# One core: the root of the graph layer's variance moved from VectorE to ScalarE and GpSimd, with its neighbours in the order rearranged

## The chip, the core and the metric

The kernel runs on one core of one Trainium2 chip. The metric is device microseconds of one execution; several runs of the same program are taken and their median counts.

## The reference, cut to what matters

Four graph layers follow each other, each added to the running node features `x` (5000 nodes, 128 features; the kernel pads to 5120). The change touches the second one, which aggregates neighbours, normalises the result per node, and feeds it to a selective state-space scan (Mamba):

```python
h = jnp.maximum(_layernorm(x, axis=-1), 0.0)
x = x + _L1_gnn_ref(h, adj, ...)

def _L1_gnn_ref(x, adj, gcn_w, gcn_b, ln_g, ln_b, ...):
    h = jax.nn.relu(adj @ x @ gcn_w + gcn_b)
    mu = h.mean(-1, keepdims=True)
    var = h.var(-1, keepdims=True)
    h = (h - mu) * lax.rsqrt(var + EPS) * ln_g + ln_b
    return _mamba(h, ...)

def _mamba(h, ...):        # L = 5000 steps, 256 channels, 16 states
    xc, z = h @ w_in
    u = silu(causal_conv4(xc) + conv_b)
    dt, B, C = softplus(u @ .. @ w_dt + b_dt), u @ .., u @ ..
    hst = exp(dt * A) * hst + dt * B * u     # step by step over the nodes
    y = (hst @ C + u * D_skip) * silu(z)
    return y @ w_out
```

`rsqrt(var + EPS)` is what moves. It is made as `exp(-0.5 * ln(var + EPS))` followed by one Newton step.

## The kernel before, in words

The nodes are cut into ten chunks of 512 (`NB` = 10, four tiles of 128). The function `mamba` runs chunk by chunk, with a hand-written order on each engine; engines meet only through semaphores, and each engine takes its instructions strictly in the order written. `chunks` writes chunk 0, then a loop over pairs of chunks, then three chunks after it. In a chunk there are 16 states (`ST`), and for each state n:

- GpSimd makes `bx` = dt·u·B for state n (`times_b`, L777, 128x1024). It runs up to four states ahead (`LAG` = 4): it may write slot n only when VectorE has finished the scans of state n-4.
- ScalarE makes `da` = exp(dt·A) (L951, 128x512), one for each half of the channels; the chunk's 32 of them are counted u = 0 to 31. There are three buffers, so number u waits for scan u-3.
- VectorE runs two scans (`scans`, L993, 128x512 each), and multiplies the states with C (`times_c`, L1001, 128x1024) for 12 of the 16 states; GpSimd does the other four (L787).
- TensorE spreads a row of C over the partitions (`spread_c`, L1135) ahead of each product on VectorE, and adds each product into the output bank (`add_one`, L1151).

Besides the current chunk c, each engine works on the *front* of chunk c+1 (aggregated nodes, normalisation, convolution, projections, step size) and the *back* of chunk c-1 (gate, transposes, output projection). The front is one long chain through a single PSUM bank, `misc`: users take it in a fixed sequence, each waiting until the one before has emptied it. In order: GCN (node projection), YT0 and YT1 (the two transposed halves of the output of c-1), T_H (the normalised nodes transposed, L1086), U0 and U1 (convolution, L1100), OUT (output of c-1), Z0, PROJ, DT0 and DT1 (step size), C_ROWS, Z1.

The normalisation lies early in that chain. ScalarE fetches the node block (`take_nodes`, L828, at u = 4); VectorE takes mean and variance at state 1 (`gcn_stats`, L1020 to L1026, the last adding EPS); ScalarE makes the logarithm and exponential at u = 8 (`var_root`); VectorE makes the Newton step and the shift at state 3 (`refine_root`, L1031 to L1039, five instructions on 128x4); ScalarE normalises at u = 10 (`normalize`, L833) and then empties YT1 at u = 11; TensorE transposes at state 4; ScalarE copies the result to `h_t` at u = 13 (L844); TensorE convolves it at states 5 and 6; ScalarE takes the halves `us` at u = 16 and 18 and runs the SiLUs with two table loads right after the second (`silus`); softplus ends at u = 27, then GpSimd makes the step size (`step_size`), on which the next chunk's `bx` and `da` rest. At state 8 VectorE adds the output of c-1 to `x` (`add_out`, L1013).

TensorE also aggregates the neighbours of chunk c+2: 80 products of 128x512 (L1174) per chunk, dealt out over the 16 states by the table `FILL`:

```python
FILL = (2, 14, 4, 4, 8, 0, 0, 6, 2, 4, 8, 4, 12, 8, 4, 0)
```

Of the kernel before, what the change touches and what calls it, by code (L numbers as in the profile page):

```python
# [597 lines left out]
def mamba(nc, m, a, weights, tag, fused):  # L598


    with ExitStack() as ctx:
# [22 lines left out]
        state = sb("state", [P, UN])  # L624
# [14 lines left out]
        var_ready, y0_ready, ln_step, hn_ready = sem("var_ready"), sem("y0_ready"), sem("ln_step"), sem("hn_ready")  # L639
# [162 lines left out]
        def _(act):  # L802
# [176 lines left out]
        def _(dve):  # L979
# [35 lines left out]
            def gcn_stats(f):  # L1015

                n = 13 * f
# [7 lines left out]
                dve.wait_ge(ln_step, n + 8)  # L1025
                dve.tensor_scalar(var[:, :], mv[:, :, 1], LN_EPS, None, ALU.add).then_inc(var_ready, 1)  # L1026

            def refine_root(f):
                n = 13 * f + 8
                dve.wait_ge(y0_ready, 2 * f + 2)  # L1030
                dve.tensor_tensor(tmp[:, :], y0[:, :], y0[:, :], ALU.mult).then_inc(ln_step, 1)  # L1031
                dve.wait_ge(ln_step, n + 1)
                dve.tensor_tensor(tmp[:, :], tmp[:, :], var[:, :], ALU.mult).then_inc(ln_step, 1)
                dve.wait_ge(ln_step, n + 2)
                dve.tensor_scalar(tmp[:, :], tmp[:, :], -0.5, 1.5, ALU.mult, ALU.add).then_inc(ln_step, 1)
                dve.wait_ge(ln_step, n + 3)
                dve.tensor_tensor(rstd[:, :], tmp[:, :], y0[:, :], ALU.mult).then_inc(ln_step, 1)
                dve.wait_ge(ln_step, n + 4)
# [909 lines left out]
```

## Time and profile before

| | us |
|---|---|
| median of 3 runs | 1542.04 (1538.02 to 1542.77) |
| the profiled execution, whole | 1538.48 |
| its span in the trace | 1536.5 |
| VectorE busy in the span | 1154.1 (75%) |
| TensorE matmul busy | 1094.8 (71%) |
| ScalarE busy | 787.2 (51%) |
| GpSimd busy | 631.7 (41%) |

The scan stage runs from 553.7 us (first scan) to 1204 us. Before it lie the first layer and the normalisation, after it the third and fourth layer; the change leaves their code as it is. The profile names engines PE (TensorE matmul), PEld (its weight load), DVE (VectorE), ACT (ScalarE), POOL (GpSimd) and SP (the queue that issues most DMAs). A figure in brackets behind a timeline row is how long the engine sat idle before it, and what ended that. One line can stand for several instructions.

### The profile page before, as it was taken

Reading aid. Unit: us, or ns where it says so; the run is one execution under the profiler, and the core shown is the slowest. Engines: PE = TensorE matmul, PEld = TensorE weight load, DVE = VectorE, ACT = ScalarE, POOL = GpSimd, SP = SyncE. Lnnn points to the kernel's source line nnn. Section 1 sums busy time; section 2 is a strip of 40 time slices with the busy share of each in tenths; the row PEclk is TensorE's granted clock in tenths of the full one; section 3 lists DMA queues with packets and bytes.
Section 4 is the critical chain, followed back from the end, with each engine's and each line's share of the span. In section 5 each row is a group of like instructions: output and inputs, shape, how many; then the busy total and the mean of one; then the engine's idle time right before and its main releaser. Section 6 shows DMA issues by size and latency. Waiting matters only on the chain. (4 is left out here: it accounts for less than half of the span.)

```text
span 1536.5 us, 22196 instructions
## 1 busy us (share of the span) xinstructions
PE 1094.8 (71%) x6856; PEld 729.8 (47%) x6904; DVE 1154.1 (75%) x1582; ACT 787.2 (51%) x1310; POOL 631.7 (41%) x307
## 2 busy tenths in 40 slices
PE   0467667777673979898887979889676350099995
PEld 0243333444341435565555656555545250088884
DVE  5788888899886158989989899998989646613323
ACT  3755555545554356575565756657574253123333
POOL 4011111111110067887867878777879041300000
PEclk9998998998986989999999999999897665599998
DMA  8488888998872262342524324152221000145551
GB/s 259 151 324 322 317 320 314 342 336 316 324 263 86 69 217 92 123 140 69 181 77 150 117 98 149 63 175 81 69 84 55 4 1 0 68 145 165 155 171 49
DMA packets 63301, 247.45 MB, mean 161 GB/s; under 512 B 8072, under 2 KB 8720, under 8 KB 50256
## 3 DMA queue, kind: packets, MB, share of 16 engines
q1 hardware_dynamic: 47392, 217.87, 42.2%
q10 hardware_dynamic: 15840, 28.84, 4.9%
q8 instruction: 21, 0.34, 0.1%
q14 instruction: 48, 0.39, 0.1%
HBM read 217.19 MB, written 29.49 MB: 161 GB/s over the span
## 5 line engine op out<-in xcount | busy, mean ns | idle before, releaser
L993 DVE TENSOR_TENSOR_SCAN agg<-ps,state_fast,bx_fast 128x512 f32<-128x512 f32 x320 | 390.1, 1267 | 61.4 <-POOL bx_fast L777 34.2
L777 POOL TENSOR_TENSOR bx_fast<-dtu_fast,bbc_fast 128x1024 f32<-128x1024 f32 x160 | 374.6, 2360 | 103.2 <-DVE agg L993 100.1
L951 ACT ACTIVATE ps<-dts_fast,decay_fast 128x512 f32<-128x512 f32 x320 | 217.0, 686 | 127.8 <-DVE agg L993 115.5
L257 ACT ACTIVATE sign_out<-adj 128x2048 bf16<-128x2048 uint32 x100 | 191.0, 1910 | 150.5 <-DVE bits L281 150.3
L290 DVE TENSOR_TENSOR masked<-bits,ps 128x1024 bf16<-128x1024 fp8e4 x200 | 235.6, 1218 | 24.1 <-DVE bits L281 20.1
L328 PE MATMUL ps<-h_halves,masked 128*128 128x257 f16 x1600 | 232.1, 292 | 11.0 <-DVE masked L290 10.2
L454 PE MATMUL ps<-h_halves,bits_l 128*128 128x257 f16 x1600 | 178.1, 274 | 70.8 <-DMA bits_l<-adj_compact 70.8
L1174 PE MATMUL ps<-bits_fast,h_halves 128*128 128x512 fp8e4 x800 | 200.4, 392 | 24.6 <-DVE h_halves L159 24.1
L454 PEld LDWEIGHTS ps<-h_halves,bits_l 128*128 128x128 fp8e4 x1600 | 156.5, 98 | 92.3 <-issue 71.0
L316 PE MATMUL ps<-y_block,yt 16*128 16x512 bf16 x400 | 82.5, 417 | 164.6 <-DVE masked L290 90.1
L328 PEld LDWEIGHTS ps<-h_halves,masked 128*128 128x128 bf16 x1600 | 148.4, 103 | 87.1 <-issue 42.7
L1151 PE MATMUL ps<-ident,ps_fast 128*128 128x128 f32 x1280 | 178.9, 294 | 7.0 <-DVE ps_fast L1001 5.7
L1151 PEld LDWEIGHTS ps<-ident,ps_fast 128*128 128x128 f32 x1280 | 165.1, 153 | 23.9 <-issue 7.0
L1001 DVE TENSOR_TENSOR ps_fast<-agg,ps 128x1024 f32<-128x1024 f32 x120 | 144.1, 1201 | 9.6 <-remote 7.3
L1174 PEld LDWEIGHTS ps<-bits_fast,h_halves 128*128 128x128 f16 x800 | 77.7, 101 | 130.6 <-issue 39.2
L281 DVE TENSOR_SCALAR bits<-adj 128x2048 fp8e4<-128x2048 f32 x100 | 128.4, 1284 | 4.3 <-issue 3.9
L316 PEld LDWEIGHTS ps<-y_block,yt 16*128 16x128 bf16 x400 | 19.1, 92 | 215.7 <-DVE masked L290 126.1
L351 POOL TENSOR_SCALAR h_block<-h_block 128x512 f32<-128x512 f32 x10 | 21.4, 2142 | 238.1 <-DMA h_block<-in_L_gnn_h 238.1
L787 POOL TENSOR_TENSOR ps_fast<-agg,cbc_fast 128x1024 f32<-128x1024 f32 x40 | 94.5, 2363 | 0.0
L481 DVE TENSOR_TENSOR tail_s_blk<-ps,low_l 128x256 f32<-128x256 f32 x20 | 8.2, 420 | 98.1 <-ACT low_l L469 98.1
L1135 PE MATMUL ps<-c_parts_fast,pick_fast 128*128 128x512 bf16 x82 | 33.4, 407 | 64.4 <-DVE ps_fast L1001 64.2
L1100 PE MATMUL ps<-h_t_fast,conv_w_fast 128*128 128x512 f32 x160 | 73.6, 603 | 0.8 <-ACT us_fast L848 0.8
(260 smaller groups left out, 1218.8 us busy)
## 6 DMA issues: line engine op xcount, KB each, us to landing
adj<-in_adj SPq DMA_DIRECT2D x100, 1024.0 KB, 5.7
bbc_fast<-b_rows SPq DMA_DIRECT2D x80, 512.0 KB, 4.3
adj_compact<-bits ACTq DMA_DIRECT2D x100, 256.0 KB, 5.2
bits_fast<-adj_compact SPq DMA_DIRECT2D x40, 640.0 KB, 4.3
bits_l<-adj_compact SPq DMA_DIRECT2D x40, 640.0 KB, 4.0
cbc_fast<-b_rows SPq DMA_DIRECT2D x40, 256.0 KB, 4.0
x_cur<-in_x SPq DMA_DIRECT2D x1, 2560.0 KB, 9.8
h_block<-in_L_gnn_h SPq DMA_DIRECT2D x10, 256.0 KB, 5.6
```

Source lines behind the costliest of these rows:

```text
L257: act.activation(junk[:, k % 2, :], adj[:, k % RING, :].bitcast(U32), ACT.Sign, accum_out=m.nz[:, bass.ds(ib * NCH + k, 1)]).then_inc(coun ...
L281: dve.tensor_scalar(bits[:, r, :], adj[:, r, :], 1.0, None, ALU.is_equal, saturate=False).then_inc(bits_ready, 1)
L290: dve.tensor_tensor(masked[:, q % 4, :, :], bits[:, r, j * 2 * W:(j + 1) * 2 * W].rearrange("p (s n) -> p s n", s=2), m.acc[2 + q % 2][:, ...
L316: mm = pe.matmul(m.acc[2 + q % 2][:, s, :], y16[rows, (2 * q + s) * P:(2 * q + s + 1) * P], yb[rows, :], start=True, stop=True)
L328: mm = pe.matmul(m.acc[it // 2][:, it % 2, 0:HW], masked[:, q % 4, s, it * P:(it + 1) * P], m.hh[:, 2 * q + s, 0:HW], start=(q + s == 0), ...
L454: mm = pe.matmul(m.acc[2 * par + it // 2][:, it % 2, 0:HW], bits[:, k, j * W + it * P:j * W + (it + 1) * P], m.hh[:, k * QT + j, 0:HW], st ...
L777: pool.tensor_tensor(bx[:, n % LAG, :, :], dtu[:, :, :], bbc[:, n // 2 % 4, n % 2, :].unsqueeze(1).to_broadcast([P, 2, W]), ALU.mult).then ...
L951: act.activation(da[u % 3], dts[:, q, h, :], ACT.Exp, scale=decay[:, h * ST + n:h * ST + n + 1]).then_inc(a_ready, 1)
L993: dve.tensor_tensor_scan(hs[:, n % LAG, h, :], da[u % 3], bx[:, n % LAG, h, :], state[:, u:u + 1], ALU.mult, ALU.add).then_inc(scan_done, 1)
L1001: dve.tensor_tensor(ps[:, n % LAG, :, :], hs[:, n % LAG, :, :], c_bank.unsqueeze(1).to_broadcast([P, 2, W]), ALU.mult).then_inc(p_ready, 1)
L1151: mm = pe.matmul(y_bank[:, h, t * P:(t + 1) * P], ps[:, n % LAG, h, t * P:(t + 1) * P], m.ident[:, :], start=False, stop=(n == ST - 1 and ...
L1174: mm = pe.matmul(agg_bank, m.hh[:, j, half * D:(half + 1) * D], bits[:, k, jq * W:(jq + 1) * W], start=(e == 0), stop=(e == 2 * T - 1), sk ...
```

## The change

- `gcn_stats` ends with the variance; EPS is no longer added on VectorE. `var_root` on ScalarE reads the variance itself and gets EPS as a bias from a new 128x1 tile `eps`, which GpSimd fills once. It stands at u = 7 instead of 8.
- `refine_root` leaves VectorE. GpSimd does it, in seven instructions on 128x4 with a wait between each and the next (EPS is added again, and the shift takes two steps), behind its `bx` of state 6 and ahead of its product for state 2.
- `take_nodes` stands at u = 5 instead of 4, the second half of `take_u` with the SiLUs at u = 19 instead of 18, `add_out` at state 9 instead of 8.
- `FILL` deals four more products to state 1 and four more to state 2, and eight fewer to state 4.

```diff
         def _(pool):
...
+            pool.memset(eps[:, :], LN_EPS).then_inc(zeroed, 1)
+
+            def refine_root(f):
+                n = 7 * f
+                pool.wait_ge(y0_ready, 2 * f + 2)
+                pool.nop(nofuse=True)
+                pool.tensor_scalar(var[:, :], mv[:, :, 1], LN_EPS, None, ALU.add).then_inc(root_step, 1)
+                pool.tensor_tensor(tmp[:, :], y0[:, :], y0[:, :], ALU.mult).then_inc(root_step, 1)
+                pool.wait_ge(root_step, n + 2)
+                pool.nop(nofuse=True)
+                pool.tensor_tensor(tmp[:, :], tmp[:, :], var[:, :], ALU.mult).then_inc(root_step, 1)
...
+                pool.tensor_scalar(tmp[:, :], tmp[:, :], -0.5, 1.5, ALU.mult, ALU.add).then_inc(root_step, 1)
...
+                pool.tensor_tensor(rstd[:, :], tmp[:, :], y0[:, :], ALU.mult).then_inc(root_step, 1)
...
+                pool.tensor_tensor(shift[:, :], mv[:, :, 0], rstd[:, :], ALU.mult).then_inc(root_step, 1)
...
+                pool.tensor_scalar(shift[:, :], shift[:, :], -1.0, None, ALU.mult).then_inc(root_step, 1)
...
                 for n in range(ST):
                     times_b(c, q, n)
+                    if front and n == 6:
+                        refine_root(c + 1)
                     if n - LAG in ON_POOL:
                         times_c(c, n - LAG)
...
             def var_root(f):
-                act.wait_ge(var_ready, f + 1)
-                act.activation(lnv[:, :], var[:, :], ACT.Ln).then_inc(y0_ready, 1)
+                act.wait_ge(ln_step, 8 * f + 8)
+                act.activation(lnv[:, :], mv[:, :, 1], ACT.Ln, bias=eps[:, :]).then_inc(y0_ready, 1)
...
             def normalize(f):
-                act.wait_ge(ln_step, 13 * f + 13)
+                act.wait_ge(root_step, 7 * f + 7)
...
             def front_step(f, q, u):
-                if u == 4:
+                if u == 5:
                     take_nodes(f)
-                if u == 8:
+                if u == 7:
                     var_root(f)
...
-                if u == 18:
+                if u == 19:
                     take_u(f, q, 1)
                     silus(f, q)
...
-                dve.wait_ge(ln_step, n + 8)
-                dve.tensor_scalar(var[:, :], mv[:, :, 1], LN_EPS, None, ALU.add).then_inc(var_ready, 1)
-
-            def refine_root(f):
...
-                    if front and n == 3:
-                        refine_root(c + 1)
-                    if back and n == 8:
+                    if back and n == 9:
                         add_out(c - 1)
...
-            FILL = (2, 14, 4, 4, 8, 0, 0, 6, 2, 4, 8, 4, 12, 8, 4, 0)
+            FILL = (2, 18, 8, 4, 0, 0, 0, 6, 2, 4, 8, 4, 12, 8, 4, 0)
```

VectorE, states 1 to 4 of a chunk after the loop, before (`agg<-ps,state_fast,bx_fast` are the scans, `ps_fast<-agg,ps` the products with C):

```order
L1020 BN_STATS stats_fast<-by_node_fast 128x6 x4
L1024 BN_AGGR mv_fast<-stats_fast 128x2 x4
L1026 TENSOR_SCALAR var_fast<-mv_fast 128x4
L993 SCALAR_TENSOR_TENSOR agg<-ps,state_fast,bx_fast 128x512 x2
L1001 TENSOR_TENSOR ps_fast<-agg,ps 128x1024
L993 SCALAR_TENSOR_TENSOR agg<-ps,state_fast,bx_fast 128x512 x2
L1031 TENSOR_TENSOR tmp_fast<-y_fast 128x4
L1033 TENSOR_TENSOR tmp_fast<-tmp_fast,var_fast 128x4
L1035 TENSOR_SCALAR tmp_fast<-tmp_fast 128x4
L1037 TENSOR_TENSOR rstd_fast<-tmp_fast,y_fast 128x4
L1039 SCALAR_TENSOR_TENSOR shift_fast<-mv_fast,rstd_fast 128x4
L993 SCALAR_TENSOR_TENSOR agg<-ps,state_fast,bx_fast 128x512 x2
```

The same place after the change, where the scans of states 3 and 4 follow each other:

```order
L1046 BN_STATS stats_fast<-by_node_fast 128x6 x4
L1050 BN_AGGR mv_fast<-stats_fast 128x2 x4
L1019 SCALAR_TENSOR_TENSOR agg<-ps,state_fast,bx_fast 128x512 x2
L1027 TENSOR_TENSOR ps_fast<-agg,ps 128x1024
L1019 SCALAR_TENSOR_TENSOR agg<-ps,state_fast,bx_fast 128x512 x4
```

Six small instructions are gone from between the scans. GpSimd, the same chunk after the change: `bx` of states 0 to 6, the root, and the products for states 2 and 5 with three more `bx` between (before, the seven 128x4 rows were not there):

```order
L800 TENSOR_TENSOR bx_fast<-dtu_fast,bbc_fast 128x1024 x7
L768 TENSOR_SCALAR var_fast<-mv_fast 128x4
L769 TENSOR_TENSOR tmp_fast<-y_fast 128x4
L772 TENSOR_TENSOR tmp_fast<-tmp_fast,var_fast 128x4
L775 TENSOR_SCALAR tmp_fast<-tmp_fast 128x4
L778 TENSOR_TENSOR rstd_fast<-tmp_fast,y_fast 128x4
L781 TENSOR_TENSOR shift_fast<-mv_fast,rstd_fast 128x4
L784 TENSOR_SCALAR shift_fast<-shift_fast 128x4
L810 TENSOR_TENSOR ps_fast<-agg,cbc_fast 128x1024
L800 TENSOR_TENSOR bx_fast<-dtu_fast,bbc_fast 128x1024 x3
```

The seven steps stand between `bx` of state 6 and everything later on GpSimd. TensorE, states 2 to 5 before, from the first transposed half of the output (`ident,yg_fast`) to the convolution (`h_t_fast,conv_w_fast`):

```order
L1093 MATMUL ps<-ident,yg_fast 128x128 x4
L1143 MATMUL ps<-diag_skip_fast,us_fast 128x128 x8
L1174 MATMUL ps<-bits_fast,h_halves 128x512 x4
L1135 MATMUL ps<-c_parts_fast,pick_fast 128x512
L1093 MATMUL ps<-ident,yg_fast 128x128 x4
L1151 MATMUL ps<-ident,ps_fast 128x128 x16
L1174 MATMUL ps<-bits_fast,h_halves 128x512 x4
L1135 MATMUL ps<-c_parts_fast,pick_fast 128x512
L1086 MATMUL ps<-ident,by_node_fast 128x128 x4
L1151 MATMUL ps<-ident,ps_fast 128x128 x8
L1174 MATMUL ps<-bits_fast,h_halves 128x512 x8
L1100 MATMUL ps<-h_t_fast,conv_w_fast 128x512 x4
```

TensorE, the same place after the change:

```order
L1100 MATMUL ps<-ident,yg_fast 128x128 x4
L1150 MATMUL ps<-diag_skip_fast,us_fast 128x128 x8
L1181 MATMUL ps<-bits_fast,h_halves 128x512 x8
L1142 MATMUL ps<-c_parts_fast,pick_fast 128x512
L1100 MATMUL ps<-ident,yg_fast 128x128 x4
L1158 MATMUL ps<-ident,ps_fast 128x128 x16
L1181 MATMUL ps<-bits_fast,h_halves 128x512 x4
L1142 MATMUL ps<-c_parts_fast,pick_fast 128x512
L1093 MATMUL ps<-ident,by_node_fast 128x128 x4
L1158 MATMUL ps<-ident,ps_fast 128x128 x8
L1107 MATMUL ps<-h_t_fast,conv_w_fast 128x512 x4
```

The eight aggregation products between the transpose of the nodes and the convolution are gone, and state 2 has eight instead of four (state 1, just above these rows, 18 instead of 14).

## Rows read from the trace of the kernel before

**Rows 1.** Page, its first line: the span.
```profile
span 1536.5 us, 22196 instructions
```

**Rows 2.** Stretches: start:end, length; busy PE, PEld, DVE, ACT, POOL; clock.
```profile
815.50:880.50 65.00, 56.69 (x314) 36.83 (x318) 60.62 (x60) 39.66 (x77) 51.37 (x23) 0.97 0.38 123
1145.10:1200.40 55.30, 32.31 (x185) 28.23 (x188) 53.07 (x47) 26.73 (x52) 43.77 (x19) 0.76 0.15 48
```

**Rows 3.** Groups of VectorE, whole span: busy us, mean ns of one, idle before.
```profile
L1033 DVE TENSOR_TENSOR tmp_fast<-tmp_fast,var_fast 128x4 f32<-128x4 f32 x10 | 20.6, 2064 | 0.3
L1026 DVE TENSOR_SCALAR var_fast<-mv_fast 128x4 f32<-128x4 f32 x10 | 14.2, 1422 | 0.3
L1031 DVE TENSOR_TENSOR tmp_fast<-y_fast 128x4 f32<-128x4 f32 x10 | 12.6, 1261 | 0.5 <-ACT y_fast L824 0.5
```

**Rows 4.** Timeline of VectorE in one chunk: start us, duration us, instruction.
```profile
825.00 1.81 DVE L1026 TENSOR_SCALAR var_fast<-mv_fast 128x4 f32<-128x4 f32 x1
826.73 2.45 DVE L993 TENSOR_TENSOR_SCAN agg<-ps,state_fast,bx_fast 128x512 f32<-128x512 f32 x2
...
832.58 1.35 DVE L1031 TENSOR_TENSOR tmp_fast<-y_fast 128x4 f32<-128x4 f32 x1
833.97 2.27 DVE L1033 TENSOR_TENSOR tmp_fast<-tmp_fast,var_fast 128x4 f32<-128x4 f32 x1
...
836.96 2.46 DVE L993 TENSOR_TENSOR_SCAN agg<-ps,state_fast,bx_fast 128x512 f32<-128x512 f32 x2
...
858.05 3.63 DVE L993 TENSOR_TENSOR_SCAN agg<-ps,state_fast,bx_fast 128x512 f32<-128x512 f32 x3 [1.14 <-ACT ps L951]
```

**Rows 5.** Waits of VectorE in that chunk: total us, times, longest.
```profile
DVE agg L993 <- ACT ps L951: 2.2, 2, 1.1
DVE x_cur L1013 <- PE ps L1160: 1.6, 1, 1.6
```

**Rows 6.** Timeline of GpSimd in that chunk.
```profile
829.25 2.35 POOL L777 TENSOR_TENSOR bx_fast<-dtu_fast,bbc_fast 128x1024 f32<-128x1024 f32 x1 [2.46 <-DVE agg L993]
...
833.88 2.35 POOL L777 TENSOR_TENSOR bx_fast<-dtu_fast,bbc_fast 128x1024 f32<-128x1024 f32 x1
```

**Rows 7.** Timeline of ScalarE in that chunk.
```profile
836.87 1.65 ACT L833 ACTIVATE by_node_fast<-by_node_fast,shift_fast,rstd_fast 128x128 f32<-128x128 f32 x4 [3.18 <-DVE shift_fast L1039]
...
839.13 0.57 ACT L929 ACTIVATE y_t_fast<-ps 128x512 f32<-128x512 f32 x1
...
842.78 0.78 ACT L844 ACTIVATE h_t_fast<-ps,ln_b_fast,ln_g_fast 128x512 f32<-128x512 f32 x1
```

**Rows 8.** Timeline of TensorE in that chunk.
```profile
832.91 1.12 PE L1093 MATMUL ps<-ident,yg_fast 128*128 128x128 f32 x4 [3.78 <-ACTq L931]
...
840.58 0.39 PE L1135 MATMUL ps<-c_parts_fast,pick_fast 128*128 128x512 bf16 x1 [2.91 <-DVE ps_fast L1001]
840.81 0.60 PE L1086 MATMUL ps<-ident,by_node_fast 128*128 128x128 f32 x4
841.24 1.04 PE L1151 MATMUL ps<-ident,ps_fast 128*128 128x128 f32 x8
842.12 1.89 PE L1174 MATMUL ps<-bits_fast,h_halves 128*128 128x512 fp8e4 x8
843.84 3.60 PE L1100 MATMUL ps<-h_t_fast,conv_w_fast 128*128 128x512 f32 x8
```

**Rows 9.** Groups of GpSimd, whole span: the smallest and a middle-sized instruction.
```profile
L354 POOL TENSOR_TENSOR agg<-agg,l_r 128x512 f32 x10 | 10.4, 1039 | 153.4 <-DVE l_r L304 153.4
L760 POOL MEMSET state_fast<- 128x32 f32 x1 | 0.1, 129 | 0.3 <-POOLq L200 0.3
```

**Rows 10.** Timeline of GpSimd near the program's start.
```profile
5.76 5.54 POOL L567 TENSOR_SCALAR_AFFINE_SELECT spread_fast<-spread_fast 32x128 f32<-32x128 f32 x1
...
14.20 0.28 POOL L567 TENSOR_SCALAR_AFFINE_SELECT spread_fast<-spread_fast 32x128 f32<-32x128 f32 x1
```

**Rows 11.** Timeline of VectorE at that time.
```profile
5.61 5.53 DVE L111 SCALAR_TENSOR_TENSOR y_junk<-yt_chk 16x5120 bf16<-16x5120 f32 x1 [4.53 <-DMA yt_chk<-in_L_gnn_y]
```

More of the change, by code:

```diff
@@ L623, in mamba @@
         yg, y_t = sb("yg", [P, 2, W]), sb("y_t", [P, 2, W])
-        state = sb("state", [P, UN])
+        state, eps = sb("state", [P, UN]), sb("eps", [P, 1])
         if fused:
@@ L638, in mamba @@
         blk_ready, turned, s_ready = sem("blk_ready"), sem("turned"), sem("s_ready")
-        var_ready, y0_ready, ln_step, hn_ready = sem("var_ready"), sem("y0_ready"), sem("ln_step"), sem("hn_ready")
+        root_step, y0_ready, ln_step, hn_ready = sem("root_step"), sem("y0_ready"), sem("ln_step"), sem("hn_ready")
         halo, u_ready, z_ready = sem("halo"), sem("u_ready"), sem("z_ready")
@@ L761, in _ @@
             pool.memset(h_t[:, 0:TAPS - 1], 0.0).then_inc(zeroed, 1)
+            pool.memset(eps[:, :], LN_EPS).then_inc(zeroed, 1)
[8 more added lines that the diff above has]
+                pool.tensor_tensor(tmp[:, :], tmp[:, :], var[:, :], ALU.mult).then_inc(root_step, 1)
+                pool.wait_ge(root_step, n + 3)
+                pool.nop(nofuse=True)
+                pool.tensor_scalar(tmp[:, :], tmp[:, :], -0.5, 1.5, ALU.mult, ALU.add).then_inc(root_step, 1)
+                pool.wait_ge(root_step, n + 4)
+                pool.nop(nofuse=True)
+                pool.tensor_tensor(rstd[:, :], tmp[:, :], y0[:, :], ALU.mult).then_inc(root_step, 1)
+                pool.wait_ge(root_step, n + 5)
+                pool.nop(nofuse=True)
+                pool.tensor_tensor(shift[:, :], mv[:, :, 0], rstd[:, :], ALU.mult).then_inc(root_step, 1)
+                pool.wait_ge(root_step, n + 6)
+                pool.nop(nofuse=True)
+                pool.tensor_scalar(shift[:, :], shift[:, :], -1.0, None, ALU.mult).then_inc(root_step, 1)
             def step_size(f, q):
@@ L796, in body @@
                     step_size(c + 1, 1 - q)
+            refine_root(0)
             step_size(0, 0)
@@ L837, in take_h_t @@
                 if isinstance(f, int) and f == 0:
-                    act.wait_ge(zeroed, 2)
                     act.sem_inc(halo, 1)
@@ L973, in _ @@
             take_block(1)
+            act.wait_ge(zeroed, 3)
             for u in range(UN):
@@ L982, in _ @@
                 norm_on_vector(dve)
-            dve.wait_ge(zeroed, 2)
+            dve.wait_ge(zeroed, 3)
             def scans(c, n):
@@ L1015, in gcn_stats @@
             def gcn_stats(f):
-                n = 13 * f
+                n = 8 * f
                 dve.wait_ge(misc_free, use(f, GCN) + 1)
@@ L1024, in gcn_stats @@
                     dve.bn_aggr(mv[:, t, :], stats[:, t, :]).then_inc(ln_step, 1)
-                dve.wait_ge(ln_step, n + 8)
-                dve.tensor_scalar(var[:, :], mv[:, :, 1], LN_EPS, None, ALU.add).then_inc(var_ready, 1)
-            def refine_root(f):
[L1029 to L1038, printed above, removed]
-                dve.scalar_tensor_tensor(out=shift[:, :], in0=mv[:, :, 0], scalar=-1.0, in1=rstd[:, :],
-                                         op0=ALU.mult, op1=ALU.mult).then_inc(ln_step, 1)
             def body(c, q, front, agg, back):
```

1 line of the change is left out of this document (removed).

## The prediction

> **What bounds the kernel now.** I read the page first, then the stretches chunk by chunk, then the engines' timelines of one chunk in the middle of the scan stage. The program's span is 1536.5 us [rows 1]; its profiled execution took 1538.48 us, the median run 1542.04. A chunk with a front takes 65.0 us. VectorE is busy for 60.62 of them, TensorE for 56.69, GpSimd for 51.37, ScalarE for 39.66. The last chunk, which has no front, takes 55.3 us [rows 2].
>
> So VectorE comes first and TensorE close behind. Which one is late depends on the half of the chunk. In the first half VectorE runs without a wait, and TensorE idles twice, 3.78 us before the second transposed output half and 2.91 us before the transpose of the nodes, the second time directly for a VectorE product [rows 8]. From that transpose on I found almost no idle time on TensorE until the next chunk, and there VectorE waits for others: 1.6 us for the output projection before `add_out`, and twice 1.1 us for `da` from ScalarE, once behind the SiLU block and once behind the softplus [rows 5, 4]. The chunk is thus one path: VectorE up to the normalised nodes, then the chain transpose, `h_t`, convolution, SiLU, projection, softplus, with TensorE as its pace-maker.
>
> **What leaves VectorE.** The six instructions handle four numbers per partition, and three are far dearer than that: 2.06, 1.42 and 1.26 us on average [rows 3]. The timelines show why. L1033 starts at 833.97 and ends at 836.24; GpSimd's `bx` started at 833.88 and ended at 836.23 [rows 4, 6]. L1033 sits out that whole instruction, and L1026 and L1031 likewise end with one of GpSimd's. On an idle GpSimd, ahead of chunk 0, they are short; that is why the means over ten lie below the 2.27 of this chunk.
>
> The Trainium skill has this as a rule ("SBUF — State Buffer", section "Who interferes with whom"): VectorE and GpSimd share a port pair under an exclusive lock, and a VectorE operation with two SBUF inputs, or in a two-port mode, waits out a GpSimd operation that reads SBUF. The trace agrees, with the two ends 0.01 us apart.
>
> In this chunk the removal takes VectorE from 825.00 straight to the scans that started at 826.73, 1.73 us, and from 832.58 to those of 836.96, 4.38 us: 6.11 us in all [rows 4].
>
> **What arrives on GpSimd.** Seven dependent steps of 128x4. No such step is in the trace. The nearest rows are a fill of 128x32 at 0.13 us and a two-input operation of 128x512 at 1.04 us [rows 9], so the seven take between 0.9 and 7.3 us, plus hops. Four elements are nearer to 32 than to 512. The three short steps that VectorE had left, with their hops, took 836.96 - 836.24 = 0.72 us, 0.24 each [rows 4]. I take 0.28 us a step, 2.0 us. Below zero is excluded: the instructions are additional there.
>
> When do they run? `bx` of state 6 started at 829.25 because it waited for VectorE [rows 6]. VectorE is then 1.73 us early, so it ends at 829.25 - 1.73 + 2.35 = 829.87, with the exponential long there (ScalarE makes it a place earlier, behind `da` number 7, which now waits for an earlier scan). The root is ready at 831.9, and normalising starts there instead of at 836.87 [rows 7], 5.0 us earlier.
>
> **What follows on the path.** After normalising come `da`, the second output half (start 2.26 us behind the start of normalising, 0.57 us long) and a hop [rows 7]: PSUM is free at about 835.0. The VectorE product for which TensorE waited at 840.58 comes 6.1 us earlier, at 834.5. The transpose starts at the later, about 835.4 instead of 840.81, 5.4 us earlier [rows 8]. The copy to `h_t` stood at 842.78, behind a `da` that waits for VectorE; with 6.1 us less there it is not before 836.7, and the transpose ends at 836.0, so it runs from 836.9 to 837.7. The convolution began at 843.84, behind eight aggregation products of 1.89 us; these are now dealt to earlier states, so it starts with `h_t`, 6.1 us earlier if all fits, 5.4 if the transpose is what it waits for. I take 5.7.
>
> Do eight more products fit ahead of the transpose? The idle time there was 3.78 + 2.91 = 6.69 us [rows 8]; 5.4 go with the shorter chunk and 1.89 to the products, 0.6 too much. Against this, the four transposes after the long wait took 1.12 us and those of the nodes 0.60 [rows 8]; without the wait some of that returns. It fits barely, and a delay of 0.6 us would still leave the convolution 5.4 us early, since the products of state 3 overlap with `h_t`.
>
> Behind the convolution the order is as before and TensorE was busy back to back, so the rest moves forward as a block. VectorE could be faster still: `add_out` a state later no longer waits 1.6 us, and `da` number 19 now goes ahead of the SiLU block, which stalled scan 19 until 858.05 [rows 4]. But the softplus hangs on TensorE's step logits, so I expect this time to turn up as a longer wait behind the softplus. I count it as nothing; it is the price of the next rival.
>
> **The other edits.** ScalarE's logarithm reads one small tile more, on an engine that is busy 39.66 of 65.0 us [rows 2]: nothing. `take_nodes` a place later lets `da` go ahead; the node block still waits for TensorE, so nothing. `add_out` later keeps `misc` for the Z0 projection 2.5 us longer, hidden by six aggregation products and two additions on TensorE; if uncovered, about one addition, 1.04 us [rows 8], a chunk. Behind the root on GpSimd stand the product for state 2 and all later `bx`, 2.0 us later, and the DMA queue's loads that wait for them. GpSimd had 65.0 - 51.37 = 13.6 us free in a chunk [rows 2]; about 5.9 remain. The queue loads several states ahead. I cost both at nothing; without the cover 2 us a chunk.
>
> **The sum.** Nine chunks have a front (the last has none): 9 x 5.7 = 51.3 us. Ahead of chunk 0 the root stands bare: 2.0 us on GpSimd for 1.2 on an idle VectorE (five steps of 0.24), a loss of 0.8. So 50.5 us: 1538.5 - 50.5 = 1488 for the profiled execution, and from the median, 3.6 us above it, 1542.04 - 50.5 = 1491.
>
> **The rivals.**
> - *VectorE's waits go too.* If TensorE fills its remaining gaps, the chunk falls to TensorE's 56.69 us, 8.3 less: 9 x 8.3 = 75, 1467. For it: two of the three waits are addressed. Against: each gap has an owner on another engine. 0.08.
> - *GpSimd's steps are dear.* At 0.5 us each the root takes 3.5 us, the gain is 4.2 a chunk: 1506. For it: seven waits, each a round trip. Against: `bx` instructions follow each other closely. Between 0.36 and 0.7 us a step it gives 1496 to 1521. 0.12.
> - *TensorE is late already at the transpose.* If the eight products lie fully on the path, 1.89 us: gain 3.8, with 0.8 lost ahead: 1509. For it: the 0.6 us above. 0.08.
> - *Nothing is gained.* The Trainium skill ("Perfetto Trace Analysis", section "Optimizing Scalar/DVE Operations") warns that moving work from VectorE to GpSimd might not help, since they share a port. As a mechanism of this kernel: the stall stays and only changes its engine, and normalising starts when it did. That is 1542. Against: what remains on VectorE beside the seven steps are scans and products with one operand in PSUM, and `bx` kept its 2.35 us beside them [rows 6]. 0.04.
> - *Slower: each step waits out a VectorE instruction.* Near the start of the program one small GpSimd instruction took 5.54 us beside a VectorE instruction of 5.53, and 0.28 us alone [rows 10, 11]. If each of the seven waits for a scan of 1.23 us, the root takes 7 x (1.23 + 0.13) = 9.5 us, 7.5 more than I count; from 2.0 + 5.7 = 7.7 us on, the chunk is longer than before. That is 1.8 us times nine, and 1 ahead of chunk 0: 1559. Against it the same constancy of `bx`. 0.05.
>
> **How the numbers follow.** My forecast has 0.63: 1491, by itself 1482 to 1500. 0.3% is about what a measurement of this kernel tells from no change, 4.6 us. Faster: 0.63 + 0.08 + 0.12 + 0.08 = 0.91; same 0.04; slower 0.05. The range reaches to the first rival below (1468) and past the TensorE and GpSimd cases above (1516); outside are the last two rivals and the ends of two others, some 0.15.
>
> **What would show it.** In the profile after: the seven steps together near 2.0 us (a root over 7 us refutes me); VectorE without 128x4 instructions and states 3 and 4 adjacent; normalising within about 7 us of the scans' start in state 2; TensorE's two long idles gone and the convolution right behind `h_t`; chunks of about 59 us; the wait behind the softplus longer, that at `add_out` gone. If chunks shrink much less while the root is short, TensorE was the bound; if more, the softplus did not hold VectorE.

## The result and the profile after

| | before | after |
|---|---|---|
| median (lowest to highest), us | 1540.12 (1538.02 to 1542.77) | 1477.34 (1474.30 to 1478.39) |
| profiled execution, us | 1538.48 | 1474.30 |
| its span, us | 1536.5 | 1471.3 |
| VectorE busy, us | 1154.1 | 1101.9 |

The ratio is 0.9588, with a 95% interval of 0.9564 to 0.9613: 62.8 us faster by the medians, 64.2 in the profiled executions. Forecast were 1491 and 50.5 us less. 1477.34 lies inside the whole range of 1468 to 1516, but below the 1482 to 1500 that the forecast gave itself. The direction and the mechanism came as forecast, the size was a fifth too small. Where the surplus arose is the main question below.

The root stands on GpSimd now, in the chunk whose gate (the product `yg`, one VectorE instruction a chunk) starts at 796.54. GpSimd's timeline, which answers to [rows 6]:

```profile
801.63 2.35 POOL L800 TENSOR_TENSOR bx_fast<-dtu_fast,bbc_fast 128x1024 f32<-128x1024 f32 x1 [0.79 <-DVE agg L1019]
804.07 0.23 POOL L768 TENSOR_SCALAR var_fast<-mv_fast 128x4 f32<-128x4 f32 x1
804.26 0.20 POOL L769 TENSOR_TENSOR tmp_fast<-y_fast 128x4 f32<-128x4 f32 x1
...
806.01 0.23 POOL L784 TENSOR_SCALAR shift_fast<-shift_fast 128x4 f32<-128x4 f32 x1 [0.16 <-POOL shift_fast L781]
806.20 2.38 POOL L810 TENSOR_TENSOR ps_fast<-agg,cbc_fast 128x1024 f32<-128x1024 f32 x1
```

The seven steps take 2.17 us from 804.07 to 806.24, each about 0.2 us long with a hop of 0.15 behind it where the next one needs its result, and GpSimd's large products keep their 2.35 us. ScalarE's timeline, which answers to [rows 7]:

```profile
806.26 1.65 ACT L859 ACTIVATE by_node_fast<-by_node_fast,shift_fast,rstd_fast 128x128 f32<-128x128 f32 x4 [0.20 <-POOL shift_fast L784]
...
810.92 0.78 ACT L869 ACTIVATE h_t_fast<-ps,ln_b_fast,ln_g_fast 128x512 f32<-128x512 f32 x1
```

TensorE's, which answers to [rows 8] (the second half of the output is L1100, the transpose of the nodes L1093, the convolution L1107):

```profile
805.28 0.66 PE L1100 MATMUL ps<-ident,yg_fast 128*128 128x128 f32 x4 [0.17 <-ACTq L956]
805.78 1.91 PE L1158 MATMUL ps<-ident,ps_fast 128*128 128x128 f32 x16
...
809.20 0.66 PE L1093 MATMUL ps<-ident,by_node_fast 128*128 128x128 f32 x4 [0.26 <-ACTq L956]
809.69 1.04 PE L1158 MATMUL ps<-ident,ps_fast 128*128 128x128 f32 x8
811.75 3.70 PE L1107 MATMUL ps<-h_t_fast,conv_w_fast 128*128 128x512 f32 x8 [1.02 <-ACT h_t_fast L869]
```

Both traces are compared from their gates, 822.49 before and 796.54 after. Normalising starts 9.72 us behind the gate instead of 14.38, the transpose 12.66 instead of 18.32, the convolution 15.21 instead of 21.35. TensorE's idles of 3.78 and 2.91 us [rows 8] have shrunk to 0.17 and 0.26; a new one of 1.02 us stands in front of the convolution, since the eight products that hid the copy to `h_t` are gone from there.

VectorE in the second half of the chunk, to be held against [rows 4, 5]:

```profile
823.74 0.66 DVE L1039 TENSOR_TENSOR x_cur<-x_cur,ps 128x512 f32 x1
826.06 1.28 DVE L1019 TENSOR_TENSOR_SCAN agg<-ps,state_fast,bx_fast 128x512 f32<-128x512 f32 x1 [1.66 <-ACT ps L976]
828.07 1.28 DVE L1019 TENSOR_TENSOR_SCAN agg<-ps,state_fast,bx_fast 128x512 f32<-128x512 f32 x1 [0.72 <-ACT ps L976]
...
839.14 1.22 DVE L1027 TENSOR_TENSOR ps_fast<-agg,ps 128x1024 f32<-128x1024 f32 x1 [0.48 <-PE ps L1142]
841.44 2.46 DVE L1019 TENSOR_TENSOR_SCAN agg<-ps,state_fast,bx_fast 128x512 f32<-128x512 f32 x2 [1.08 <-ACT ps L976]
```

`add_out` (L1039) waits no more. Two scans behind the SiLU block wait 1.66 + 0.72 us where one waited 1.14, and the wait behind the softplus is 1.08 us, as it was. With the 0.48 us at the product these four waits come to 3.94 us; before it was 1.6 + 2.2 = 3.8. A fifth wait of 1.16 us stands at 849.66, near the end of this chunk; chunk 1 has none there, and from gate to gate chunk 4 waits 5.1 us now and waited 5.0 before.

Whole chunks, from gate to gate, answer to [rows 2] (the same columns): chunk 1, chunk 8 and the last.

```profile
618.00:677.03 59.03, 56.29 (x319) 35.29 (x318) 54.80 (x56) 41.32 (x80) 52.62 (x30) 1.00 0.41 135
...
1033.16:1092.01 58.85, 45.88 (x228) 31.91 (x228) 54.56 (x56) 41.22 (x79) 52.62 (x30) 0.82 0.27 91
1092.01:1141.50 49.49, 32.98 (x179) 27.75 (x179) 47.25 (x42) 22.22 (x42) 36.70 (x16) 0.69 0.12 43
```

TensorE is busy for 56.29 of 59.03 us in chunk 1, its clock at 1.00 throughout (0.97 in [rows 2]); VectorE has fallen to 54.80. In the last two, which aggregate nothing, TensorE is far from full.

Chunk by chunk, from gate to gate (chunk 0 from the first scan to the first gate), worked out from VectorE's timelines; the last two columns belong to experiments below:

| chunk | before | after | less | e1: root alone | e4: two places undone |
|---|---|---|---|---|---|
| 0 | 71.42 | 63.74 | 7.68 | 64.55 | 64.41 |
| 1 | 64.99 | 59.03 | 5.96 | 60.47 | 59.02 |
| 2 | 66.37 | 60.47 | 5.90 | 60.68 | 60.22 |
| 3 | 66.00 | 59.04 | 6.96 | 59.47 | 59.92 |
| 4 | 66.15 | 60.09 | 6.06 | 60.51 | 60.06 |
| 5 | 66.57 | 59.02 | 7.55 | 60.37 | 59.03 |
| 6 | 64.87 | 58.84 | 6.03 | 59.27 | 58.84 |
| 7 | 65.03 | 58.67 | 6.36 | 59.23 | 58.66 |
| 8 | 66.96 | 58.85 | 8.11 | 60.77 | 60.06 |
| 9, no front | 51.78 | 49.49 | 2.29 | 50.59 | 51.92 |
| sum | 650.14 | 587.24 | 62.90 | 595.91 | 592.14 |

Outside the table, the first scan comes 0.55 us later (554.26 instead of 553.71), though the exponential ahead of it ended 0.29 earlier: 0.84 us are lost there, where the sum had 0.8. Then, from the last gate to the last `add_out` it is 6.23 us instead of 7.86. 62.90 - 0.55 + 1.63 = 63.98 of the 64.2 us.

### The profile page after: what moved, and what is told of

Same layout as the page of the kernel before. It is cut to its first block and busy times, and to the rows that moved or that the text cites. A ratio compares the mean times of both kernels' runs of the same rounds, so it can differ in the third digit from the quotient of the medians.

```text
span 1471.3 us, 22322 instructions
## 1 busy us (share of the span) xinstructions
PE 1087.5 (74%) x6904; PEld 715.0 (49%) x6904; DVE 1101.9 (75%) x1522; ACT 788.1 (54%) x1310; POOL 643.8 (44%) x378
## 5 line engine op out<-in xcount | busy, mean ns | idle before, releaser
L1181 PE MATMUL ps<-bits_fast,h_halves 128*128 128x512 fp8e4 x800 | 194.7, 386 | 24.1 <-DVE h_halves L159 24.1
L1158 PE MATMUL ps<-ident,ps_fast 128*128 128x128 f32 x1280 | 170.0, 284 | 3.1 <-DVE ps_fast L1027 2.9
L1158 PEld LDWEIGHTS ps<-ident,ps_fast 128*128 128x128 f32 x1280 | 156.0, 147 | 25.1 <-issue 7.2
L1107 PE MATMUL ps<-h_t_fast,conv_w_fast 128*128 128x512 f32 x160 | 73.1, 599 | 8.9 <-ACT h_t_fast L869 8.0
L354 POOL TENSOR_TENSOR agg<-agg,l_r 128x512 f32 x10 | 10.4, 1038 | 154.0 <-DVE l_r L304 154.0
```

Source lines behind the costliest of these rows:

```text
L1158: mm = pe.matmul(y_bank[:, h, t * P:(t + 1) * P], ps[:, n % LAG, h, t * P:(t + 1) * P], m.ident[:, :], start=False, stop=(n == ST - 1 and ...
L1181: mm = pe.matmul(agg_bank, m.hh[:, j, half * D:(half + 1) * D], bits[:, k, jq * W:(jq + 1) * W], start=(e == 0), stop=(e == 2 * T - 1), sk ...
```

## The experiments

The kernel before ran beside each group of experiments, at 1540.65, 1540.85 and 1541.13 us.

**e1: the root alone.** The changed kernel with everything but the root put back.

```diff
-                if u == 5:
+                if u == 4:
                     take_nodes(f)
...
-                if u == 19:
+                if u == 18:
                     take_u(f, q, 1)
...
-                    if back and n == 9:
+                    if back and n == 8:
                         add_out(c - 1)
...
-            FILL = (2, 18, 8, 4, 0, 0, 0, 6, 2, 4, 8, 4, 12, 8, 4, 0)
+            FILL = (2, 14, 4, 4, 8, 0, 0, 6, 2, 4, 8, 4, 12, 8, 4, 0)
```

> The root on ScalarE and GpSimd as in the changed kernel (the exponential at da number 7); the products dealt as before, take_nodes, the SiLU block and add_out where they stood before. Theory A, the root carries the gain: the transpose of the nodes comes about 5.6 us earlier, eight products of 1.9 us still stand between it and the convolution and cost 0.6 us beyond h_t, so a chunk with a front is 5.0 to 5.4 us shorter and the time is 1490 to 1497. Theory B, the re-deal and the later places carry a large part: the convolution stays within 4 us of where it was, chunks 3.8 us or less shorter, 1507 or more.

1486.86 us, ratio 0.9651 (0.9633 to 0.9668): 53.8 us of the 63.3 that the whole change gains on 1540.65. That is 3 us below the 1490 to 1497 of theory A and far from theory B's 1507: the root carries most of the gain. Of its full chunks 1 and 5 stand out, 1.4 us longer than in the changed kernel where the others are 0.2 to 0.6 longer. For chunk 1 TensorE's timeline shows why. First chunk 1 (60.47 us), then chunk 3 (59.47); L1158 are the sixteen additions, L1093 the transpose:

```profile
629.68 0.66 PE L1100 MATMUL ps<-ident,yg_fast 128*128 128x128 f32 x4 [1.89 <-ACTq L956]
630.17 3.37 PE L1158 MATMUL ps<-ident,ps_fast 128*128 128x128 f32 x16
...
634.66 0.60 PE L1093 MATMUL ps<-ident,by_node_fast 128*128 128x128 f32 x4
...
750.82 0.66 PE L1100 MATMUL ps<-ident,yg_fast 128*128 128x128 f32 x4 [1.89 <-ACTq L956]
751.31 1.91 PE L1158 MATMUL ps<-ident,ps_fast 128*128 128x128 f32 x16
...
754.74 0.65 PE L1093 MATMUL ps<-ident,by_node_fast 128*128 128x128 f32 x4 [0.26 <-ACTq L956]
```

The stretches around the additions (length; busy PE, PEld, DVE, ACT, POOL; granted clock):

```profile
630.00:634.00 4.00, 4.00 (x22) 3.56 (x20) 4.00 (x5) 3.62 (x9) 3.81 (x4) 0.57 0.26 106
751.00:754.50 3.50, 3.47 (x25) 2.44 (x24) 3.50 (x4) 3.30 (x8) 3.20 (x5) 1.00 0.33 135
```

The same wait of 1.89 us stands ahead of both. In chunk 1 the granted clock behind it is 0.57 of 2.4 GHz, mostly at the lower level of 1.2; the additions take 1.46 us more, the transpose comes 13.73 us behind the gate instead of 12.66, and the chunk is 1.0 us longer. A wait of TensorE can thus be paid for twice, and not in every chunk. Chunk 5 is another case: its additions take 1.91 us, and VectorE waits 0.80 us for the node block there.

**e2: all but the root.** The kernel before with the new deal of products, `take_nodes`, the logarithm, SiLU and `add_out` at their new places.

```diff
-            FILL = (2, 14, 4, 4, 8, 0, 0, 6, 2, 4, 8, 4, 12, 8, 4, 0)
+            FILL = (2, 18, 8, 4, 0, 0, 0, 6, 2, 4, 8, 4, 12, 8, 4, 0)
...
-                    if back and n == 8:
+                    if back and n == 9:
                         add_out(c - 1)
```

> The kernel before with the new deal of products, take_nodes and the logarithm at their new places, SiLU and add_out later; the root stays on VectorE. Theory A: the convolution already starts 0.3 us behind h_t there, so taking eight products away from in front of it gains at most 0.3 us a chunk, 2 to 3; add_out later gains its 2.2 us wait in the last chunk and about as much in the one before it: 1532 to 1540. Theory B, the places are worth a large part of the gain by themselves: 1525 or less.

1537.72 us, ratio 0.9961 (0.9930 to 0.9992): by the median theory A: the places are worth 2.9 us without the root. But only one of the ten runs lies in theory A's range. Four took 1527.6 to 1529.1 us, five 1540 to 1544, one 1535; the granted clock over the whole program is 0.895 to 0.896 in the four and 0.885 to 0.889 in the five. What decides between the groups is not shown. The profiled run took 1543.86. In that, chunks 1 to 8 took between 64.66 and 68.49 us. In chunk 2, of 68.46 us, TensorE waited 4.41 us, and then (timeline of TensorE):

```profile
711.19 0.39 PE L1135 MATMUL ps<-c_parts_fast,pick_fast 128*128 128x512 bf16 x1 [4.41 <-DVE ps_fast L1001]
...
714.22 6.04 PE L1100 MATMUL ps<-h_t_fast,conv_w_fast 128*128 128x512 f32 x8 [0.72 <-ACT h_t_fast L844]
```

The convolution (L1100 in this kernel) takes 6.04 us instead of 3.60; the granted clock from 713 to 720 was 0.57. Here the slow stretch falls on the path itself.

**e3: the old deal of products** in the changed kernel.

```diff
-            FILL = (2, 18, 8, 4, 0, 0, 0, 6, 2, 4, 8, 4, 12, 8, 4, 0)
+            FILL = (2, 14, 4, 4, 8, 0, 0, 6, 2, 4, 8, 4, 12, 8, 4, 0)
```

> The changed kernel with the products dealt as before (eight of them between the transpose and the convolution). Theory A: the eight take 1.9 us where TensorE now waits 1.0 us for h_t, so the convolution is 0.7 to 0.9 us later in each chunk with a front: 1483 to 1486. Theory C, TensorE has room later in the chunk: 1477 to 1479. The rival of the prediction, the eight fully on the path: 1494.

1483.11 us, ratio 0.9627 (0.9607 to 0.9647): 5.8 us over the changed kernel, at the edge of what theory A expected. Undisturbed chunks take 59.47 us instead of 59.03, so the eight products cost 0.44 us there, not 0.7 to 0.9; the rest stands in chunk 2 (61.91 instead of 60.47, granted clock 0.97), in chunk 8 (59.69 instead of 58.85) and in the later first scan (557.36 instead of 554.26), of which 1.0 us arose ahead of the root and is not the deal's.

**e4: `add_out` and SiLU back at their old places** in the changed kernel.

```diff
-                if u == 19:
+                if u == 18:
                     take_u(f, q, 1)
...
-                    if back and n == 9:
+                    if back and n == 8:
                         add_out(c - 1)
```

> The changed kernel with add_out back at state 8 and the SiLU block back behind da number 18. Theory A, TensorE is the pace-maker behind the convolution: chunks with TensorE fully loaded keep their 59.0 us, only the last two, where TensorE has no aggregation to do, lose some 2 us each: 1480 to 1482. Theory D, what the forecast missed (12 us) came from these two places in every chunk: a wait of 1.6 us and one of 1.1 us are back nine times, 1488 to 1495.

1483.32 us, ratio 0.9627 (0.9609 to 0.9644), 6.0 us over the changed kernel. The waits of 1.6 us at `add_out` and of 1.1 us behind SiLU are back in each chunk, and chunks 1, 2 and 4 to 7 are no longer than without (table): theory D falls. What is lost stands at the ends: 0.67 us in chunk 0, 1.21 in chunk 8, 2.43 in chunk 9. In the last two TensorE has no aggregation left, and VectorE sets the pace. The size at the end varies: in e1, where the same two places are undone, chunk 9 loses 1.10. The total is a little above the 1480 to 1482 expected, with 0.88 us in chunk 3. The first scan is 1.16 us later, but that much arose ahead of the root, in code that this edit leaves alone.

**e7: the port by itself.** The kernel before, its root still on VectorE; one operand of each instruction comes from a PSUM bank (the step on `tmp` alone becomes a product of two operands for that).

```diff
-                dve.tensor_tensor(tmp[:, :], tmp[:, :], var[:, :], ALU.mult).then_inc(ln_step, 1)
+                dve.tensor_tensor(tmp[:, :], tmp[:, :], near, ALU.mult).then_inc(ln_step, 1)
...
-                        refine_root(c + 1)
+                        dve.wait_ge(a_ready, c * UN + 9)
+                        refine_root(c + 1, da[2][:, 0:BT])
```

> The kernel before, its root still six instructions of 128x4 on VectorE at the same places, but one operand of each is read from a PSUM bank (a decay tile that stands ready there) instead of SBUF. The root's values are then meaningless; the amount of work is the same. Theory A, the instructions are long because they sit out a GpSimd instruction over SBUF: each takes about 0.2 us instead of up to 2.3, normalising starts some 4.7 us earlier as in the changed kernel, and without anything on GpSimd the time is 1486 to 1494. Rival, a small dependent instruction is dear on VectorE by itself: 1536 to 1544 as before.

1494.32 us, ratio 0.9698 (0.9680 to 0.9715), 0.3 us above theory A's 1494. Not an instruction was taken from VectorE, and 46.5 us are gained, most of the 53.8 that moving the root gives at the old places (e1). Its VectorE timeline:

```profile
683.36 0.16 DVE L1026 TENSOR_SCALAR var_fast<-ps 128x4 f32<-128x4 f32 x1
...
689.56 0.13 DVE L1031 TENSOR_TENSOR tmp_fast<-y_fast,ps 128x4 f32<-128x4 f32 x1
689.73 0.16 DVE L1033 TENSOR_TENSOR tmp_fast<-tmp_fast,ps 128x4 f32<-128x4 f32 x1
```

GpSimd's at the same time:

```profile
682.79 2.36 POOL L777 TENSOR_TENSOR bx_fast<-dtu_fast,bbc_fast 128x1024 f32<-128x1024 f32 x1
...
688.56 2.35 POOL L787 TENSOR_TENSOR ps_fast<-agg,cbc_fast 128x1024 f32<-128x1024 f32 x1
```

L1026 runs from 683.36 in the middle of a GpSimd instruction, and takes 0.16 us instead of 1.81; L1031 and L1033 likewise, 0.13 and 0.16 us instead of 1.35 and 2.27 [rows 4].

**e8: its control.** The same added waits, all operands in SBUF.

```diff
+                        dve.wait_ge(a_ready, c * UN + 9)
                         refine_root(c + 1)
```

> Control for the run with one operand in PSUM: the kernel before with the same two added waits for a decay tile ahead of the root's instructions, but all operands in SBUF as they were. Theory A: the waits are long since met, the three instructions are as long as before, 1537 to 1544. Rival, the added waits themselves moved the instructions past GpSimd's: 1500 or less.

1540.85 us, ratio 1.0005 (0.9986 to 1.0023): theory A. The three are long again:

```profile
693.49 1.81 DVE L1026 TENSOR_SCALAR var_fast<-mv_fast 128x4 f32<-128x4 f32 x1
...
701.06 1.35 DVE L1031 TENSOR_TENSOR tmp_fast<-y_fast 128x4 f32<-128x4 f32 x1
702.45 2.28 DVE L1033 TENSOR_TENSOR tmp_fast<-tmp_fast,var_fast 128x4 f32<-128x4 f32 x1
```

So it was neither the added waits nor the smallness of the instructions, but what they read. The Trainium skill ("SBUF — State Buffer", section "Who interferes with whom") says that a VectorE instruction with at most one SBUF input, outside the two-port modes, does not contend with GpSimd; 0.16 us beside a running `bx` agrees.

**e5 and e6: a longer root.** Six and sixteen more dependent steps behind the seven.

```diff
+                for k in range(6):
+                    pool.wait_ge(root_step, n + 7 + k)
+                    pool.nop(nofuse=True)
+                    pool.tensor_scalar(shift[:, :], shift[:, :], 1.0, None, ALU.mult).then_inc(root_step, 1)
```

> The changed kernel with six more dependent 128x4 steps behind the seven on GpSimd (shift times 1.0). The seven take 2.17 us from the first start to the last end, 0.31 each, so six add 1.9 us. Theory A, normalising, the second y_t copy and h_t stand in one row on ScalarE and all move with it: 1.9 us in each of nine chunks and once ahead of them, 1477 + 19 = 1496 (a few us more if TensorE's clock falls in the longer waits). Rival, GpSimd's root has slack: less than 5 us, 1482 or below.

1504.74 us, ratio 0.9775 (0.9743 to 0.9807), 27.4 us over the changed kernel instead of 19. No slack, so the rival falls, but a step costs more than expected: an added one, which always waits for the one ahead, takes 0.38 us from start to start, and six take 2.26. Ten times that is 22.6, so 1496 was too low. The other 4.8 us were not taken apart; the granted clock is 0.97 in most chunks instead of 1.00, and ahead of chunk 0 the first half of the convolution takes 5.16 us instead of 3.70.

> The same with sixteen more steps, 5.0 us, a root of 7.1 us. The prediction put break-even with the kernel before at a root of 7.7 us a chunk. Theory A: ten times 5.0 us, 1527, with clock losses up to 1540, so still not slower than the kernel before. Rival, the delay also holds up GpSimd's products and the scans behind them: more than one for one, over 1542, slower than the kernel before.

1549.41 us, ratio 1.0049 (1.0032 to 1.0067): slower than the kernel before, by half a per cent. ScalarE waits for a root that runs from 843.66 to 851.84 in this chunk:

```profile
851.87 1.65 ACT L863 ACTIVATE by_node_fast<-by_node_fast,shift_fast,rstd_fast 128x128 f32<-128x128 f32 x4 [6.21 <-POOL shift_fast L788]
```

The root is 8.2 us long and 6.0 longer than in the changed kernel; ten times 6.0 makes 60, measured are 72. TensorE's clock has a part in the surplus (0.92 to 0.95 in chunks 1 to 7 instead of 1.00), as ahead of chunk 0:

```profile
529.32 1.09 PE L1097 MATMUL ps<-ident,by_node_fast 128*128 128x128 f32 x4 [6.04 <-ACT by_node_fast L863]
531.34 6.58 PE L1111 MATMUL ps<-h_t_fast,conv_w_fast 128*128 128x512 f32 x8 [0.93 <-ACT h_t_fast L873]
538.69 3.70 PE L1111 MATMUL ps<-h_t_fast,conv_w_fast 128*128 128x512 f32 x8 [0.78 <-ACT us_fast L877]
```

Behind a wait of 6.04 us the first half of the convolution takes 6.58 us, the second 3.70. The first scan comes 11.9 us later than in the changed kernel, of which the steps are 6.0 and 0.9 arose ahead of the root; chunks 1 to 8 are 6.3 to 7.5 us longer. Theory A's 1540 is missed, and the time is the one that the rival named (over 1542). Of the rival's mechanism VectorE shows nothing: no scan behind the first waits for a `bx` of GpSimd. It waits for ScalarE's `da` instead, 78.3 us in the scan stage against 34.0 in the changed kernel. How much of the 12 us is the clock was not measured.

**e9: TensorE kept busy.** The kernel of e2 with 21 products a chunk made twice, in front of the two long waits.

```diff
-                        aggregate(g, sum(FILL[:n]), FILL[n])
+                        aggregate(g, sum(FILL[:n]), FILL[n], {2: 3, 3: 18}.get(n, 0))
```

> The kernel with the new deal and places but the root on VectorE (it took 1538 us), plus 21 aggregation products a chunk made twice: three at state 2 and eighteen at state 3, 4.5 us of work put where TensorE waited 0.6 to 1.8 and 4.4 us. The aggregated values are wrong by that. Theory E, the chunks there were 64.7 to 68.5 us long because the granted clock fell behind those waits and the convolution took up to 6.0 us instead of 3.6: with TensorE busy the clock stays at 1.00, every chunk takes 64.7 or less, and the time is 1518 to 1526 although there is more work. Rival, the clock follows something else or does not matter: 1538 or more.

1532.88 us, ratio 0.9952 (0.9933 to 0.9970): above the 1518 to 1526 of theory E, and between the two groups of e2's runs, so the times alone settle nothing. The profiles say more: with the work added, the granted clock is 1.00 in the chunks that had 0.95, the convolution that took 6.04 us takes 3.70, and the two chunks of 68.46 and 64.82 us take 66.20 and 63.61:

```profile
711.77 0.39 PE L1135 MATMUL ps<-c_parts_fast,pick_fast 128*128 128x512 bf16 x1 [0.53 <-DVE ps_fast L1001]
...
714.79 3.70 PE L1100 MATMUL ps<-h_t_fast,conv_w_fast 128*128 128x512 f32 x8 [1.32 <-ACT h_t_fast L844]
```

From the first scan to the last gate it is 637.63 us instead of 652.49 in e2's profiled run, one of its longer group. Not all of that is the clock's: chunk 8, which has no product made twice and a granted clock of 0.82 in both, is 1.48 us shorter too. Part goes back ahead of chunk 0, where the doubled products delay the first scan from 557.00 to 560.27. That filling the wait takes the slow stretch away is shown, in all four runs by the granted clock of the program (0.902 to 0.907, where e2 has at most 0.896); what the clock costs the kernel before in sum is not settled by these runs.

**e10, e11, e12: what bounds the changed kernel.** e10 fills the new idle of 1.02 us with four products from state 7, e11 puts the SiLU block behind decay number 20, e12 does both.

```diff
-            FILL = (2, 18, 8, 4, 0, 0, 0, 6, 2, 4, 8, 4, 12, 8, 4, 0)
+            FILL = (2, 18, 8, 4, 4, 0, 0, 2, 2, 4, 8, 4, 12, 8, 4, 0)
...
                 if u == 19:
                     take_u(f, q, 1)
-                    silus(f, q)
                 if u == 20:
+                    silus(f, q)
                     take_z(f, q, 0)
```

> The changed kernel with four aggregation products taken from state 7 and dealt to state 4, right ahead of the convolution, where TensorE waits 1.02 us for h_t. Theory A, TensorE is the pace-maker behind the convolution: the wait is filled, everything behind state 7 comes 0.87 us earlier, chunks with a front take 58.1 us, 1468 to 1472. Rival, ScalarE's chain from h_t over SiLU to the scans sets the chunk: 1476 to 1479.

> The changed kernel with the SiLU block one place later on ScalarE, behind da number 20, so that VectorE waits there for one scan's decay instead of two. Theory A, TensorE sets the pace, so what VectorE gains here it waits longer for the C row and the softplus: 1474 to 1479, no change to speak of. Rival, VectorE's 2.4 us of waits at the SiLU block are on the path: 1.3 us a chunk, 1464 to 1467.

> Both of these edits in the changed kernel. Theory A: as with the products alone, 1468 to 1472. If after that edit VectorE's waits at the SiLU block have come onto the path, the two together give more than either: 1460 to 1467.

| | median, us | ratio (95%) | chunk 1, us |
|---|---|---|---|
| changed kernel | 1477.34 | 0.9588 (0.9564 to 0.9613) | 59.03 |
| e10 | 1472.78 | 0.9553 (0.9520 to 0.9586) | 58.19 |
| e11 | 1476.66 | 0.9582 (0.9551 to 0.9613) | 59.04 |
| e12 | 1470.30 | 0.9540 (0.9508 to 0.9571) | 58.18 |

In e10 the idle ahead of the convolution is 0.16 us, and the chunk gives up 0.84 of the 0.87 us expected: TensorE is the pace-maker. Its median is just above the 1472 expected. In e11 VectorE waits once instead of twice, and as long (waits in chunk 4: total, times, longest):

```profile
DVE agg L1019 <- ACT ps L976: 4.7, 3, 2.5
```

It was 4.6 us in four waits in the changed kernel, and the chunk is the same to 0.01 us. e12 takes 58.18 us a chunk, like e10; the rival of a second gain falls. e12 is faster than both kernels, by some 7 us against the changed one: its runs lie at 1468.9 to 1474.3 us, those of the changed kernel at 1474.3 to 1478.4.

## Why the prediction was right, and where it was not

- *VectorE bounds the first half, TensorE paces the second.* Right. e4 and e11 give and take VectorE waits of 1 to 2.5 us without changing a full chunk; e10 takes 0.87 us from TensorE and gains 0.84.
- *The 128x4 instructions sit out GpSimd's.* Right, by e7 and e8.
- *Seven steps, 2.0 us, normalising 5.0 us earlier.* 2.17 us and 4.66. The estimate of 0.28 a step was good for the mixed chain (0.31), low for a strictly dependent step (0.38).
- *Transpose 5.4, convolution 6.1 us earlier, counted 5.7.* 5.66 and 6.14; undisturbed chunks fell by 5.9 to 6.1 us. The transpose now waits for the second copy of the output, not for VectorE, and the convolution for `h_t`, as worked out.
- *The eight products fit.* They do: ahead of the transpose TensorE waits 0.26 us still. That they had to move is worth 0.44 us a chunk (e3).
- *What `add_out` and SiLU give up comes back behind the softplus; counted as nothing.* Half right. In full chunks it comes back, but behind SiLU (1.14 us became 2.38), and the softplus wait stayed at 1.08. In the last two chunks it does not come back: 1.21 and 2.43 us (e4; 1.10 for the last in e1).
- *"9 x 5.7 = 51.3".* This is the step that missed. One chunk's gain was put in for all nine, and nothing for what follows. The nine gave 60.61 us, the last 2.29. The 1.63 us behind the last gate belong to the profiled execution and not to the change, as is shown below. Chunks 1, 2, 4, 6 and 7 account for 1.8 us of the 9.3 in excess; chunks 0, 3, 5 and 8 for 7.5. Part of this differs from run to run: the profiled execution is the shortest of the four (1474.30 us, the others 1476.5 to 1478.4), and e8, which does the work of the kernel before, shows 67.16 and 67.11 us in chunks 2 and 4.

For chunks 3 and 5 the reason stands in the trace of before. TensorE's timeline in chunk 3, where [rows 8] show chunk 4:

```profile
773.26 0.61 PE L1135 MATMUL ps<-c_parts_fast,pick_fast 128*128 128x512 bf16 x1 [4.43 <-DVE ps_fast L1001]
...
776.22 2.77 PE L1174 MATMUL ps<-bits_fast,h_halves 128*128 128x512 fp8e4 x8
```

The windows of that stretch and of the one behind the last gate in the kernel before (columns as in [rows 2]):

```profile
773.00:779.00 6.00, 5.74 (x22) 4.09 (x23) 6.00 (x7) 3.35 (x8) 4.88 (x3) 0.58 0.00 0
...
1203.85:1212.73 8.88, 4.94 (x24) 4.29 (x24) 1.91 (x3) 1.23 (x3) 0.00 (x0) 0.81 0.00 0
```

The eight products take 2.77 us instead of 1.89 [rows 8], the convolution is 1.0 us later behind the gate, and VectorE then waits 2.20 us at its next product with C, whose C row stands behind the convolution on TensorE (the trace has no record of that row, so this is read from the order). In chunk 5 the wait was 2.58 us. e8 shows the same slow stretch in these two chunks, with waits of 1.4 us. In the changed kernel the clock is 1.00 in chunks 1 to 7, and VectorE does not wait at this place. That the clock is the cause in these two chunks was read from the traces, not tried on the kernel before. I had read the windows of one chunk, in which the slow stretch (832.91, transposes of 1.12 us) lay ahead of another wait and cost nothing. Behind the last gate the same 24 matmuls ran at 0.81 before and at 1.00 after, but that is not the change's doing: e10, e11 and e12, which contain it, take 7.59 to 7.83 us from the gate to the `add_out` at 0.78, like the kernel before (7.86 us, 0.78). Chunk 8 holds the 1.21 us of e4; chunk 0, which has no output of an earlier chunk to add, got 0.67 from those places and the rest with the root (e1: 6.87 in all). Why it gained more than the others was not tried.

Of the rivals, the slower one came closest to a measurement: it set break-even at a root of 7.7 us, and e6, at 8.2, is 8.6 us slower than the kernel before. Its rule gives 9 x 0.5 + 7.0 ahead of chunk 0 = 11.5. That each step would wait out a VectorE scan did not happen: the steps take 0.19 to 0.23 us beside scans that run from 802.58 to 807.38, each with one operand in PSUM, and as little ahead of chunk 0, where VectorE is idle. The first rival's time, 1467, lies nearer to the result than the forecast by a few us, but its mechanism did not occur: VectorE still waits 3.9 us or more in a full chunk.

## What to carry to other kernels

The tiny VectorE instructions that ended exactly with a GpSimd instruction were not slow, they were waiting: 1.35 to 2.28 us with their operands in SBUF, 0.13 to 0.16 with one in PSUM. In such a case see what they read, and either move them or give them an operand in PSUM. A gain per chunk has to be added up over all chunks from the trace, with the ends and the granted clock of each looked at, since the same wait cost 1.0 us more in one chunk than in another (e1). Parts that differ between two profiled runs of like kernels, as the end behind the last gate did, are no gain of the change. Where two engines take turns as the bound, shifting waits on the one that is ahead gives nothing until it comes to the chunks in which the other has less to do.

## What was not expected of the hardware

TensorE works on at a low clock behind some waits and not behind others: behind the same idle of 1.89 us sixteen additions took 3.37 us in one chunk and 1.91 in another (e1). What the slow stretch hits decides its price, from nothing to 2.4 us on half a convolution in e2 (6.04 us) and 2.9 in e6 (6.58), and a kernel with 4.5 us more TensorE work a chunk ran chunks 1 to 7 in 1.1 to 2.3 us less (e9, against e2's profiled run). Dependent 128x4 steps on GpSimd cost 0.31 to 0.38 us each, alike beside a busy VectorE and beside an idle one.
